# A decoder layer's self-attention: the one key beyond each query tile moved from the value matmul to VectorE

### Which function is being tuned?

```python
def reference(x, ctx_1024, mask, Wq, Wk, Wv, ...):      # x is 2048 x 256, ctx_1024 is 1601 x 256
    x = x + self_attention(layernorm(x), Wq, Wk, Wv)
    x = x + cross_attention(layernorm(x), ctx_1024, ctx_1024, mask, ...)   # 16 heads of 16
    x = x + ffn(layernorm(x), w1, conv_w, conv_b, w2)      # quantised 256 -> 1024, conv, silu, -> 256
    return x

def self_attention(x, Wq, Wk, Wv):
    ...
    Qr = _rotate(Q, cos, sin)
    Kr = _rotate(K, cos, sin)
    scores = jnp.einsum('bqd,bkd->bqk', Qr, Kr) / jnp.sqrt(jnp.float32(d))
    mask = jnp.tril(jnp.ones((T, T), dtype=bool), k=1)     # each query sees one key beyond itself
    scores = jnp.where(mask[None, :, :], scores, -jnp.inf)
    attn = jax.nn.softmax(scores, axis=-1)
    out = jnp.einsum('bqk,bkd->bqd', attn, V)
    return out
```

### Which lines change?

The transposed blocks of tile i are now i + 1 instead of i + 2, so there are 40 groups. The weight of the extra key (column 128 (i + 1) of `probs`, which is zero for all but the last query) is multiplied by the inverse row sum on the last 32 partitions. ScalarE issues a transfer of 1 KB inside SBUF that brings the extra key's value row to partition 127 of a buffer whose other rows are zero. After the residual VectorE adds weight times value row on the last 32 partitions. The buffers of transposed groups go from four to three, and the plan's tasks are spread anew over the 40 groups.

```diff
@@ -180,6 +180,7 @@
 TAIL = S2 - WIDE * BANK
 NMAX = HG * (QT * WIDE + 1)
 LEAD = 16
+LAST_ROWS = slice(P - 32, P)
 PER = TILES // QB
 CTX_GROUPS = [(a, min(a + 4, KT)) for a in range(0, KT, 4)]
 QK_ORDER = [1, 0, 3, 2, 5, 4, 7, 6]
@@ -194,7 +195,7 @@
 
     groups, through = [], []
     for i in range(TILES):
-        tiles = (width(i) + P - 1) // P
+        tiles = i + 1
         groups += [(i, range(a, min(a + 4, tiles))) for a in range(0, tiles, 4)]
         through.append(len(groups))
     return groups, through
@@ -251,28 +252,26 @@
         add(0, "qk3 qk2 kv4 kv5")
         add(1, "v2 v3 kv6 kv7 ctx4 ctx5")
         add(2, "wp0 nm2 kv8 kv9 ctx6 ctx7 kv10 kv11")
-        add(3, "kv12 kp0 turn4 turn5 wq0")
-        add(4, "qk5 pk0")
-        add(5, "qk4 qn0 un0")
-        add(6, "v4 v5 kh0 kh1 kh2 kh3 qm0")
-        add(7, "kf0 kf1 kh4 kh5 qt0 qt1")
-        add(8, "kf2 kf3 kh6 kh7 q0 q1 nm3")
-        add(9, "kf4 kf5 kh8 kh9 qs0 turn6 turn7")
-        add(10, "kf6 kf7 kh10 kh11 qk7")
-        add(11, "kf8 kf9 kh12 qk6")
-        add(12, "kf10 kf11 v6 v7 qz0")
-        add(13, "kf12 feats0 qs1")
-        add(15, "qn1")
-        add(16, "qm1")
-        add(17, "qt2 qt3")
-        add(18, "q2 q3")
+        add(3, "kv12 kp0 turn4 turn5 wq0 qk5 pk0")
+        add(4, "qk4 qn0 un0")
+        add(5, "v4 v5 kh0 kh1 kh2 kh3 qm0")
+        add(6, "kf0 kf1 kh4 kh5 qt0 qt1")
+        add(7, "kf2 kf3 kh6 kh7 q0 q1 nm3")
+        add(8, "kf4 kf5 kh8 kh9 qs0 turn6 turn7")
+        add(9, "kf6 kf7 kh10 kh11 qk7")
+        add(10, "kf8 kf9 kh12 qk6 kf10 kf11")
+        add(11, "v6 v7 qz0 kf12 feats0 qs1")
+        add(13, "qn1")
+        add(14, "qm1")
+        add(15, "qt2 qt3")
+        add(16, "q2 q3")
         add(first_group(12) + 1, "qn2")
         add(first_group(12) + 2, "qm2")
         add(first_group(12) + 3, "qt4 qt5")
         add(first_group(13) + 1, "q4 q5")
         add(first_group(13) + 3, "feats1")
         units = [("max", (0, j)) for j in range(NMAX)]
-        for g in range(14, NG):
+        for g in range(first_group(8), NG):
             opening = g == first_group(GROUP[g][0])
             for where in ((self.end,) if opening else (self.mid, self.end)):
                 for n in range(2 if g < first_group(10) else 1):
@@ -314,7 +313,9 @@
         kT = area.place("kT", [P, CH, T])
         v_sb = area.place("v_sb", [P, TILES, D])
         probs = [area.place(f"probs2_{i}", [P, T]) for i in range(2)]
-        probsT = area.place("probsT", [P, 4, BANK])
+        probsT = area.place("probsT", [P, 3, BANK])
+        v_extra = area.place("v_extra", [P, 2, D])
+        extra_weight = area.place("extra_weight", [P, 2])
         normed_at = area.at
         normed = area.place("normed1", [P, PER, D])
         normedT = area.place("normedT1", [P, CH, BANK])
@@ -392,6 +393,8 @@
         probs_clear = sem("probs_clear")
         s_full, bias_ready, probs_ready = sem("s_full"), sem("bias_ready"), sem("probs_ready")
         tp_full, tp_copied = sem("tp2_full"), sem("tp2_copied")
+        extra_clear, extra_loaded, extra_used = sem("extra_clear"), [sem(f"extra_loaded{n}") for n in range(2)], sem("extra_used")
+        weight_ready = sem("extra_weight_ready")
         pv_done, x1_done = sem("pv_done"), sem("x1_done")
         block = st.enter_context(nc.Block())
         SCALE = float(D) ** -0.5
@@ -517,15 +520,25 @@
                     act.wait_ge(probs_clear, i + 1)
                 if i >= 2:
                     act.wait_ge(tp_full, THROUGH[i - 2])
+                    act.wait_ge(weight_ready, i - 1)
                 nc.scalar.activation(probs[i % 2][:, 0:width(i)], s_ps[:, 0:width(i)], ACT.Exp, bias=bias[:, i:i + 1],
                                      scale=SCALE, accum_out=total[:, i:i + 1]).then_inc(probs_ready, 1)
 
+            def last_row_value(i):
+
+                act.wait_ge(v_copied, (i + 1) // 2 + 1)
+                if i >= 2:
+                    act.wait_ge(extra_used, i - 1)
+                else:
+                    act.wait_ge(extra_clear, 1)
+                act.dma_start(v_extra[P - 1:P, i % 2, :], v_sb[0:1, i + 1, :]).then_inc(extra_loaded[i % 2], 16)
+
             def copy_group(g):
                 act.wait_ge(tp_full, g + 1)
-                if g >= 4:
-                    act.wait_ge(pv_done, g - 3)
+                if g >= 3:
+                    act.wait_ge(pv_done, g - 2)
                 n = len(GROUP[g][1]) * P
-                nc.scalar.activation(probsT[:, g % 4, 0:n], tp[g % 2][:, 0:n], ACT.Copy).then_inc(tp_copied, 1)
+                nc.scalar.activation(probsT[:, g % 3, 0:n], tp[g % 2][:, 0:n], ACT.Copy).then_inc(tp_copied, 1)
 
             act.wait_ge(consts, 9)
             preload(ACT.Sqrt)
@@ -533,6 +546,8 @@
             exps(0)
             tasks(PLAN.end[-1])
             for g, (i, tiles) in enumerate(GROUP):
+                if g == first_group(i) and i + 1 < TILES:
+                    last_row_value(i)
                 copy_group(g)
                 if g == min(first_group(i) + 1, THROUGH[i] - 1) and i + 1 < TILES:
                     exps(i + 1)
@@ -555,6 +570,7 @@
             nc.gpsimd.affine_select(out=causal[:], in_=causal[:], compare_op=ALU.is_ge, fill=MASKED, base=1,
                                     pattern=[[-1, P + 1]], channel_multiplier=1).then_inc(consts, 1)
             nc.gpsimd.memset(k_f[:, KT - 1, :], 0.0).then_inc(tail_clear, 1)
+            nc.gpsimd.memset(v_extra[:], 0.0).then_inc(extra_clear, 1)
             near = 3 * P
             for cols in (slice(0, near), slice(near, T)):
                 for i in range(2):
@@ -761,13 +777,25 @@
                 v_steps.then(nc.vector.tensor_reduce(neg_row[:, i:i + 1], s_ps[:, 0:width(i)], AX.X, ALU.max, negate=True))
                 nc.vector.tensor_scalar(bias[:, i:i + 1], neg_row[:, i:i + 1], SCALE, None, ALU.mult).then_inc(bias_ready, 1)
 
-            def residual(i):
+            def weights(i):
+
                 dve.wait_ge(probs_ready, i + 1)
                 v_steps.then(nc.vector.reciprocal(total_inv[:, i:i + 1], total[:, i:i + 1]))
+                if i + 1 < TILES:
+                    nc.vector.tensor_tensor(extra_weight[LAST_ROWS, i % 2:i % 2 + 1], probs[i % 2][LAST_ROWS, (i + 1) * P:(i + 1) * P + 1],
+                                            total_inv[LAST_ROWS, i:i + 1], ALU.mult).then_inc(weight_ready, 1)
+
+            def residual(i):
                 dve.wait_ge(pv_done, THROUGH[i])
                 nc.vector.scalar_tensor_tensor(x_sb[:, i, :], o_ps[:, 0:D], total_inv[:, i:i + 1], x_sb[:, i, :],
                                                ALU.mult, ALU.add).then_inc(x1_done, 1)
                 dve.wait_ge(x1_done, i + 1)
+                if i + 1 < TILES:
+                    dve.wait_ge(weight_ready, i + 1)
+                    dve.wait_ge(extra_loaded[i % 2], 16 * (i // 2 + 1))
+                    nc.vector.scalar_tensor_tensor(x_sb[LAST_ROWS, i, :], v_extra[LAST_ROWS, i % 2, :], extra_weight[LAST_ROWS, i % 2:i % 2 + 1],
+                                                   x_sb[LAST_ROWS, i, :], ALU.mult, ALU.add).then_inc(extra_used, 1)
+                    dve.wait_ge(extra_used, i + 1)
                 v_steps.then(nc.vector.bn_stats(stats[:, i, :], x_sb[:, i, :]))
                 v_steps.then(nc.vector.bn_aggr(meanvar[:, i, :], stats[:, i, :]))
 
@@ -780,6 +808,7 @@
                         row_max(i + 1)
                     if i:
                         residual(i - 1)
+                    weights(i)
                 tasks(PLAN.mid[g])
                 tasks(PLAN.end[g])
             residual(TILES - 1)
@@ -938,8 +967,7 @@
                         pe.wait_ge(x1_done, i)
                 for j in mine:
                     n = j - tiles[0]
-                    k = min(P, width(i) - j * P)
-                    last = nc.tensor.matmul(o_ps[:, 0:D], probsT[0:k, g % 4, n * P:(n + 1) * P], v_sb[0:k, j, :],
+                    last = nc.tensor.matmul(o_ps[:, 0:D], probsT[:, g % 3, n * P:(n + 1) * P], v_sb[:, j, :],
                                             start=j == 0, stop=g == THROUGH[i] - 1 and j == tiles[-1])
                     if j == tiles[-1]:
                         last.then_inc(pv_done, 1)
```

### Where does the old version spend its time?

The page is one execution under the profiler, slowest core; times in us unless marked ns, Lnnn a source line. Parts: engine busy times, 40 slices in busy tenths (PEclk is TensorE's granted clock), DMA queues, the critical chain, the costliest instruction groups (busy, mean ns, idle before and its releaser), DMA issues. The chain is left out here.

```text
span 948.5 us, 17927 instructions
## 1 busy us (share of the span) xinstructions
PE 838.0 (88%) x7058; PEld 369.9 (39%) x7058; DVE 722.0 (76%) x1368; ACT 652.2 (69%) x1170; POOL 200.3 (21%) x263
## 2 busy tenths in 40 slices
PE   5698988999889789999999999999999999757665
PEld 2355565556556323323222322232232222235453
DVE  2645754554443889999999999999999994759973
ACT  1122441331223399999999999999999999946786
POOL 2420223000000000032233213330101000550664
PEclk9899999999999799999999999999999999969998
DMA  8000000000000100000000000000000000000002
GB/s 286 22 23 1 1 2 1 0 1 1 1 0 1 72 19 2 2 2 1 2 2 2 2 2 2 2 2 2 2 2 2 2 2 1 2 0 1 1 12 78
DMA packets 8561, 13.29 MB, mean 14 GB/s; under 512 B 989, under 2 KB 6814, under 8 KB 8222
## 3 DMA queue, kind: packets, MB, share of 16 engines
q1 hardware_dynamic: 8334, 11.36, 3.5%
q10 hardware_dynamic: 144, 0.79, 0.3%
HBM read 9.92 MB, written 2.10 MB: 13 GB/s over the span
## 5 line engine op out<-in xcount | busy, mean ns | idle before, releaser
L1311 ACT ACTIVATE xprobs<-xs_ps 128x512 f32<-128x512 f32 x805 | 428.3, 596 | 25.5 <-PE xs_ps L1452 12.2
L1339 DVE TENSOR_REDUCE part_max<-m_ps 128x1 f32<-128x512 f32 x704 | 426.8, 680 | 12.9 <-PE m_ps L1428 10.9
L1463 PE MATMUL xo_ps<-xprobs,values_sb 128*32 128x256 f32 (+1 forms) x3328 | 269.1, 394 | 15.4 <-ACT outT L1287 6.8
L1452 PE MATMUL xs_ps<-q_feats,key_feats 52*128 52x512 f16 x805 | 242.1, 385 | 5.4 <-ACT xprobs L1311 3.9
L1428 PE MATMUL m_ps<-key_feats,q_feats 50*128 50x512 f16 x704 | 215.7, 384 | 0.0
L1463 PEld LDWEIGHTS xo_ps<-xprobs,values_sb 128*32 128x32 f32 (+1 forms) x3328 | 67.5, 108 | 153.8 <-ACT xprobs L1311 129.7
L1452 PEld LDWEIGHTS xs_ps<-q_feats,key_feats 52*128 52x128 f16 x805 | 53.3, 94 | 174.6 <-ACT xprobs L1311 140.1
L528 ACT ACTIVATE probsT<-tp 128x512 f32<-128x512 f32 (+3 forms) x43 | 23.4, 544 | 133.0 <-PE tp L928 133.0
L942 PE MATMUL o_ps<-v_sb,probsT 128*128 128x256 f32 x302 | 78.5, 386 | 3.2 <-DVE x_sb L768 3.2
L942 PEld LDWEIGHTS o_ps<-v_sb,probsT 128*128 128x128 f32 x302 | 52.9, 190 | 14.9 <-issue 6.7
L761 DVE TENSOR_REDUCE neg_row<-s_ps 128x1 f32<-128x129 f32 (+15 forms) x16 | 20.6, 1290 | 45.4 <-PE s_ps L920 45.4
(11 more groups left out here) (251 smaller groups left out, 1069.5 us busy)
## 6 DMA issues: line engine op xcount, KB each, us to landing
x_sb<-x_dram SPq DMA_DIRECT2D x4, 512.0 KB, 8.5
out_dram<-x_sb SPq DMA_DIRECT2D x8, 256.0 KB, 2.1
ctx_sb<-ctx_in_dram SPq DMA_DIRECT2D x1, 1536.0 KB
cos_sb<-cos_dram SPq DMA_DIRECT2D x4, 256.0 KB, 5.0
sin_sb<-sin_dram SPq DMA_DIRECT2D x4, 256.0 KB, 5.4
q_feats<-max_rows SPq DMA_DIRECT2D x64, 2.0 KB
w1f<-w_dram SPq DMA_DIRECT2D x1, 1024.0 KB, 5.7
w2f<-w_dram SPq DMA_DIRECT2D x1, 1024.0 KB, 7.8
```

The source lines that it names most:

```text
L1311: nc.scalar.activation(probs[n % 2][0:keys, h, :], score_bank(r, k, h)[0:keys, :], ACT.Exp, scale=1.0 / GAIN).then_inc(exps_done, 1)
L1339: nc.vector.tensor_reduce(parts[:, t, h, c:c + 1], bank[:], AX.X, ALU.max).then_inc(max_read, 1)
L1452: nc.tensor.matmul(score_bank(r, k, h)[0:keys, :], key_feats[half, (r % GROUPS * HG + h) // 2, k * P:k * P + keys], q_feats[r % GROUPS][ha ...
L1463: last = nc.tensor.matmul(o_ps[h * 32:(h + 1) * 32, cols], values_sb[0:keys, k, g * HG + h, :], probs[n % 2][0:keys, h, cols], start=k == ...
```

### How fast was the old version?

| | us |
|---|---|
| median of 3 timed runs | 952.02 |
| lowest and highest | 951.96 and 953.07 |
| the profiled execution's own time | 950.49 |
| its span | 948.5 |
| TensorE busy in the span | 838.0 |
| VectorE busy | 722.0 |
| ScalarE busy | 652.2 |

### What happened to the run time?

Change in run time: +0.92%.

| kernel | median us | lowest to highest | ratio to before (95% interval) |
|---|---|---|---|
| before | 951.99 | 950.42 to 953.07 | |
| changed | 960.98 | 958.92 to 961.73 | 1.0092 (1.0071 to 1.0114) |

What follows compares the result with a forecast made beforehand. The prediction took TensorE to bound the self-attention, about 50 to 310 us of the span. It summed 952.0 - 12.7 removed + 3.5 of new waits = 942.8 us, range 939.2 to 948.0, with 0.91 for faster.

Steps and rivals of the forecast that it cites:

- The removed work: Self-attention, TensorE: 15 of 151 transposes (2.4 us) and 30 records of the one-partition value matmul (10.4 us), together 12.7 us.
- Added on VectorE, off the path, mostly: Self-attention: 15 one-column products and 32-partition multiply-adds, at most 0.7 us a tile, some 10 us, with VectorE half idle.
- The new waits: Self-attention: TensorE waits 3 to 4 us more for VectorE's residual and maxima, with fewer matmuls as cover and 40 groups.
- The clock: Self-attention: TensorE's granted clock read as 1.00 in four stretches of 50 us; the sum holds no clock term.
- The way named for the other side: Self-attention: ScalarE's transfer and VectorE's longer residual each delay the next value matmul about 1 us a tile; about 955 us.
- The cross-attention and feed-forward are untouched: Behind the self-attention: no change in time was claimed, and the sum has no term for these stages.

### Why was the prediction wrong?

The prediction took 12.7 us of TensorE's work out of a stage that TensorE bounds, put 3.5 us of new waits against it, and came to 942.8 us. The kernel took 960.98 us.

- **The removed work was sized about right.** The 30 records of one-partition value matmuls and 15 transposes are gone. They had filled 10.4 and 2.4 us.
- **"Added on VectorE, off the path, mostly" is the step that failed.** The size was right: the 32-partition add took 0.48 us in 14 of 15 tiles and the weight 0.16 us, with the gaps about 0.7 us a tile. VectorE was busy only 22 to 32 of each 50 us from 50 to 300 us. But it works in order, and the add stood in each tile's opening group, ahead of the copies and maxima that empty the PSUM banks for which TensorE stands next. That the add comes after the signal which frees the value accumulator did not help: another bank was waited for. With VectorE's additions put into the kernel before, no matmul removed and no transfer (but three buffers of transposed groups instead of four, as the changed kernel has), the kernel took 963.75 us, 12.1 us more than before. With the additions left in, but done behind the opening group's other tasks, together with the layernorm statistics and the reciprocal, the changed kernel took 946.78 us instead of 960.98. With nothing added it took 948.19 us. These last two kernels have three buffers too, so the buffers are not the cost.
- **The new waits were forecast at 3 to 4 us.** TensorE's waits of over half a microsecond, 40 to 360 us, grew from 27.2 to 41.1 us, so by 13.9: more than the whole removal. Of this about 3.7 us comes from the removal and from the plan's tasks standing in 40 groups instead of 43 (30.9 us with nothing added), the forecast's own term; the other 10.2 us comes with the additions. Where the wait for the copies of `key_feats`, which empty a PSUM bank, grew from 1.62 to 3.54 us, TensorE came 0.7 us earlier and VectorE's copies 1.2 us later.
- **The clock was put at nothing.** TensorE's granted clock was 1.00 throughout 50 to 300 us before. In the changed kernel it fell to 0.50 four times, at the end of waits of 2.75, 3.54, 2.09 and 2.77 us or just behind them, and the falls cost 3.4, 1.7, 1.7 and 1.7 us of full clock, 8.5 in all. Waits of 2.62 and 2.08 us in the same kernel let it stay, so the length of a single wait does not decide it. Eight value records that had taken 1.89 us took 3.56 us behind the second. With the waits filled by useless transposes the clock stayed up to 264 us and the last exponentials came 6.3 us earlier, though the total gained only 3.8 us. That the engine has two levels and drops to the lower when it has not been busy is also what the Trainium skill says, in "TensorE: Matmul & The Clock Gate", Part 1. The trace agrees: the granted clock fell from 1.00 to 0.50 at those four waits.
- **The sum as it was:** with the waits counted over 40 to 360 us and the clock over 50 to 370 us, where the kernel before loses 6.8 us of full clock and the changed one 17.1 (the 8.5 us above, and 8.5 us behind 300 us), it is 12.7 us removed, 13.9 us of waits and 10.3 us of clock added, so +11.5 us, against 9.0 us measured and 10.2 us of span. For the kernel with nothing added the same sum is 3.7 + 5.1 - 12.7 = -3.9 (948.19 us measured, -3.5), for the kernel before with VectorE's additions 8.9 + 5.1 = 14.0 (963.75 us, +12.1). The sum is an account and not exact: lost clock need not cost in full where TensorE waits again soon after, which no run here measures by itself.
- **The way named for the other side was half right.** The prediction's way to a slower kernel gave about 955 us, by the transfer and by VectorE's longer residual delaying the next value matmul. VectorE was the cause, but through the plan's tasks: waits for the residual were 3.2 us before and 3.3 us after. The transfer is not needed to explain the loss, as the kernel before slows by 12.1 us without it, and with all 15 transfers kept and VectorE's additions done later the kernel took 946.78 us; issued on ScalarE it took 0.50 to 0.60 us a time, and ScalarE waits 142.9 us for TensorE's transposes there, 40 to 312 us. It was not tried alone.
- **What the removal is worth here.** With nothing added it gave 3.5 us of its 12.7; with all work kept and VectorE's order changed 4.9. In the latter the last exponentials begin 8.8 us earlier than before (281.21 against 290.01 us); the rest is lost behind the self-attention (next point).
- **"The cross-attention and feed-forward are untouched" missed too.** From the first score matmul of the cross-attention to the end of the span the kernel before needs 622.1 us and the changed kernel 625.0, so 2.9 of the 10.2 us of span arise there. With the add later it is 628.1 us, with the waits filled 628.5; with nothing added, and in the kernel before with VectorE's additions, 622.5. The full clock lost between that matmul and 700 us goes along with it: 1.7 us in the kernels with 622.1 and 622.5 us, 5.1 in the changed kernel, 6.8 with the add later and with the waits filled. Behind 700 us these last two lose 5.1 and 7.0 us more than the kernel before. Why the clock falls there as it does stays open.

The main cause, then: 0.7 us a tile of VectorE work, small and on a half idle engine, set ahead of work that TensorE needs next; the waits that it opened, and the clock that they let fall, cost more than the 12.7 us removed. Put into the kernel before, without any removal, this work made it 12.1 us slower; with the removal in and this work done behind the tasks that TensorE waits for, the kernel was 4.9 us faster than before.

### What carries over to other kernels?

Work moved to a half idle engine is free only if nothing that the bounding engine waits for stands behind it in that engine's order. Look for the next bank or buffer it releases, not only for the signal of the step it extends, and place additions behind those releases: the same instructions, in another place (the add with the statistics and the reciprocal), were worth 14.2 us. Where the bounding engine is TensorE at a granted clock of 1.00, put a price on each new wait of 2 us or so beyond the wait itself, since the clock may fall there (1.7 or 3.4 us a fall in this kernel, though not at every such wait).

### What did the runs show of the hardware?

- An add on 32 partitions and 256 columns took 483 to 484 ns, the residual on 128 partitions and 256 columns 473 to 485 ns: a quarter of the partitions saved nothing.
- One of the 15 adds took 867 ns instead of 484, at 121.09 us, while GpSimd ran tensor operations (two from 120.38 us, 1.29 us in all). The other runs show more such cases, each beginning while a tensor operation of GpSimd was under way: 0.88 us with the waits filled, 0.77 and 1.41 us with the add later. In the kernel before with VectorE's additions the add began first, at 124.11 us, and kept its 0.48 us, while GpSimd's two operations from 124.23 us took 1.52 us instead of 1.30. Beside a memset of GpSimd an add kept its 0.48 us, and so did one that began 0.2 us before the end of a tensor operation. The add has two tensor operands in SBUF; the residual, one of whose operands lies in PSUM, never took over 486 ns in any run. The Trainium skill ("GPSIMD Engine Reference", section 1, Specifications) says that GpSimd's SBUF interfaces are shared with VectorE, with contention for instructions of two SBUF inputs; these cases agree, and no run was made to test it alone.
- The one-partition value matmul was no cheaper than a full one: 0.35 us a record against 0.25. It always stood last in its tile, and whether its place or its form makes the difference is not shown.
